# An output projection started on half its input, late steps moved inside the chunk, a copy moved from ScalarE to VectorE

**Profile.** How to read it: one execution, slowest core, us unless ns; L and a number is a source line. 1 busy time by engine, 2 the same in 40 slices (tenths; PEclk the granted TensorE clock), 3 DMA queues, 4 the chain that set the end, 5 groups by cost and what they waited for, 6 DMA issues and landing times.

```text
span 4157.8 us, 61566 instructions; the slowest of 8 cores (4139.5 to 4157.8 us)
## 1 busy us (share of the span) xinstructions
PE 3315.3 (80%) x21768; PEld 1991.4 (48%) x21768; DVE 1385.1 (33%) x2034; ACT 1552.7 (37%) x2577; POOL 130.7 (3%) x213
## 2 busy tenths in 40 slices
PE   0877778778787877433489999999999999999997
PEld 0444444444444444201155666656656566565664
DVE  0344444444444454388821111111111111111111
ACT  0233333333333333288843333333333333333332
POOL 0000000000000000000000000000000000000000
PEclk9999899888998898655589999999999999999998
DMA  6222222222222222233301100010000100001000
GB/s 114 58 71 72 72 72 71 72 72 72 71 72 72 72 76 67 76 107 104 106 31 36 36 31 31 31 36 36 31 31 31 41 32 31 31 31 41 31 31 21
DMA packets 77971, 231.30 MB, mean 56 GB/s; under 512 B 7760, under 2 KB 24400, under 8 KB 77664
## 3 DMA queue, kind: packets, MB, share of 16 engines
q1 hardware_dynamic: 36944, 136.90, 10.4%
q0 software_dynamic: 40736, 90.46, 8.4%
HBM read 185.65 MB, written 67.11 MB: 61 GB/s over the span
## 4 chain that ended last, share of the span: by engine, by line
PE 64%; ACT 14%; DVE 11%; issue 5%; DMA 4%; ACTq 0%; DVEq 0%; SPq 0%; POOL 0%; POOLq 0%
PE pH L955 19%; PE pA L937 10%; PE pB L937 10%; PE pR L275 5%; PE pOA L401 4%; PE pOB L401 3%; PE pR L298 3%; PE pD L275 2%; PE pD L298 2%; DVE osq L360 2%; ACT x_fm L919 2%; ACT h L944 2%; DVE rowsA L325 1%; DVE o2f_sb L391 1%; ACT out L839 1%
## 5 line engine op out<-in xcount | busy, mean ns | idle before, releaser
L955 PE MATMUL pH<-WpjT,h 128*128 128x512 bf16 x4096 | 1092.1, 391 | 40.4 <-ACT h L944 40.4
L937 PE MATMUL pA<-x_fm,WfcT 128*128 128x256 bf16 x4096 | 568.1, 285 | 93.9 <-ACT x_fm L919 93.9
L955 PEld LDWEIGHTS pH<-WpjT,h 128*128 128x128 bf16 x4096 | 403.9, 100 | 353.1 <-issue 96.9
L937 PE MATMUL pB<-x_fm,WfcT 128*128 128x256 bf16 x4096 | 566.4, 284 | 0.0
L937 PEld LDWEIGHTS pA<-x_fm,WfcT 128*128 128x128 bf16 x4096 | 414.1, 102 | 275.9 <-issue 123.1
L937 PEld LDWEIGHTS pB<-x_fm,WfcT 128*128 128x128 bf16 x4096 | 415.8, 102 | 170.4 <-issue 7.2
L944 ACT ACTIVATE h<-pA,bfc_sb 128x256 bf16<-128x256 f32 x512 | 242.7, 474 | 642.8 <-PE pA L937 638.7
L944 ACT ACTIVATE h<-pB,bfc_sb 128x256 bf16<-128x256 f32 x512 | 242.8, 474 | 562.4 <-PE pB L937 555.4
L1006 DVE TENSOR_TENSOR r<-pH,x1tm 128x512 f32<-128x512 f32 x128 | 88.6, 692 | 992.3 <-PE pH L995 982.3
L275 PE MATMUL pR<-x_fm,WqT 128*128 128x512 bf16 x768 | 186.9, 400 | 111.0 <-DMA x_fm<-xT 109.8
L401 PE MATMUL pOA<-WoT,o2f_sb 128*128 128x512 bf16 x512 | 153.8, 454 | 65.1 <-DVE o2f_sb L391 65.1
(11 more groups left out here) (166 smaller groups left out, 3901.0 us busy)
## 6 DMA issues: line engine op xcount, KB each, us to landing
x_tm<-x SPq DMA_DIRECT2D x16, 2048.0 KB, 9.4
x1tm<-x1s SPq DMA_DIRECT2D x32, 1024.0 KB, 4.9
y<-out POOLq DMA_DIRECT2D x64, 512.0 KB, 3.2
x1s<-x1o POOLq DMA_DIRECT2D x60, 512.0 KB, 3.9
wst_sb<-wfcT SPq DMA_DIRECT2D x32, 512.0 KB, 4.5
x_fm<-xT POOLq DMA_DIRECT2D x16, 1024.0 KB, 10.5
wst_sb<-wprojT SPq DMA_DIRECT2D x32, 512.0 KB, 3.7
wstg<-wfcT SPq DMA_DIRECT2D x32, 512.0 KB, 4.1
```

The costliest lines, as they stand in the source:

```text
L937: e.matmul(p[:, 0:T2], WfcT[:, d_ * FF + f_ * 128:d_ * FF + f_ * 128 + 128], x1_fm[:, d_ * T2:(d_ + 1) * T2], start=(d_ == 0), stop=(d_ == ...
L955: e.matmul(pH[ii * 2 + hf][:], h1_sb[bb][:, ii * 128:ii * 128 + 128], WpjT[:, f_ * D + hf * 512:f_ * D + hf * 512 + 512], start=(f_ == 0), ...
```

**Starting point.**

- time, median of 2 runs: 4170.59 us (4158.63 to 4182.55)
- profiled execution, its own time: 4159.42 us
- its span, slowest core: 4157.8 us
- busy TensorE (matmul): 3315.3 us, 80%
- busy ScalarE: 1552.7 us, 37%
- busy VectorE: 1385.1 us, 33%
- chain that ended last: PE 64%, ACT 14%, DVE 11%, issue 5%, DMA 4%

**Computes.**

```python
# attention, per chunk and head
scores = mask * (q @ k.T)
o      = q @ state + scores @ v
state  = state + k.T @ v
o      = rmsnorm(o / max(abs(sum(q * cumsum(k))), 1))
x      = layernorm(x + o @ Wo.T)
# feed-forward: Wq = round(W / scale) * scale, scale = max|W| / 127
h = gelu(x @ Wq_fc.T + b_fc + 2 * (x @ A_fc.T) @ B_fc.T)
y = layernorm(x + h @ Wq_proj.T + b_proj + 2 * (h @ A_proj.T) @ B_proj.T)
```

**Patch.** Four edits. The output projection's 16 matmuls are reordered, so that the 8 that read the first half of `o2f_sb` (copied by ScalarE) stand ahead of the wait for the second half (copied by VectorE). The last tile's four stores of `x1s` are issued by GpSimd, as those of the other tiles are. The late step is emitted behind the two mask operations of a chunk, and so ahead of the state copy and of the chunk's output copies, and no longer behind them. The second half of a quantization job's LoRA copy goes from ScalarE to VectorE.

```diff
                     P.wait("tensor", fr["pZ"])
-                    P.wait("tensor", fr["pSA"])
                     P.wait("tensor", fr["pOA"])
                     P.wait("tensor", fr["pOB"])
                     for half, po in [(0, pOA), (1, pOB)]:
-                        for h in range(H):
+                        for h in range(4):
...
-                                          start=(h_ == 0), stop=(h_ == 7)))
+                                          start=(h_ == 0), stop=False))
+                    P.wait("tensor", fr["pSA"])
+                    for half, po in [(0, pOA), (1, pOB)]:
+                        for h in range(4, H):
...
+                                          start=False, stop=(h_ == 7)))
...
-                    eng, qs = (("sync", "ld") if t == NT1 - 1
-                               else ("gpsimd", "gd"))
-                    P.wait(eng, t_x1)
-                    t_st = P.op(eng, qs, lambda e: e.dma_start(
+                    P.wait("gpsimd", t_x1)
+                    t_st = P.op("gpsimd", "gd", lambda e: e.dma_start(
...
                 m1 = P.op("vector", "ve", lambda e: e.tensor_tensor(
                     sTm_sb[:, 512:1024], pSB[:], mask4[:], OP.mult))
                 fr["pSA"], fr["pSB"] = m0, m1
+                if late_steps:
+                    late_steps.pop(0)()
...
                 fr["pD"] = dn_toks[ic]
-                if late_steps:
-                    late_steps.pop(0)()
...
-            ev1 = P.op("scalar", "ac", lambda e, bb=b:
-                       e.copy(lora_sb[bb][:, 512:1024], pU2[:]))
+            P.wait("vector", tk)
+            P.wait("vector", qstate["lora"][b])
+            ev1 = P.op("vector", "ve", lambda e, bb=b:
+                       e.tensor_copy(lora_sb[bb][:, 512:1024], pU2[:]))
```

More of the change, by code:

```diff
@@ L402, in f @@
                                           WoT[:, h_ * D + hf * 512:h_ * D + hf * 512 + 512],
-                                          start=(h_ == 0), stop=(h_ == 7)))
+                                          start=(h_ == 0), stop=False))
+                    P.wait("tensor", fr["pSA"])
+                    for half, po in [(0, pOA), (1, pOB)]:
+                        for h in range(4, H):
+                            P.em("tensor", lambda e, p=po, h_=h, hf=half:
+                                 e.matmul(p[:], o2f_sb[:, h_ * 128:h_ * 128 + 128],
+                                          WoT[:, h_ * D + hf * 512:h_ * D + hf * 512 + 512],
+                                          start=False, stop=(h_ == 7)))
                     t_wo = P.close("tensor", "pe")
```

**After the run.** New time over old: 0.9901, so faster.

The changed kernel takes 0.9901 of the time before, 95% interval 0.9874 to 0.9927, so it is about 1% faster. Its median is 4122.1 us (12 runs, 4108.79 us the lowest), against 4182.55 us for the kernel before (11 runs, 4148.65 us the lowest). Both sets hold some runs in which one die ran at a lower clock; the ratio leaves those out.

What follows compares the result with a forecast made beforehand. A TensorE, VectorE and ScalarE loop was taken to bound the attention pass, nearly full VectorE and ScalarE the quantization. Terms -32 -39 -5 +33 +4 sum to -39 us, from 4170.6 to about 4132 us; range 4095 to 4167 us.

Steps and rivals of the forecast that it cites:

- Starting the projection on the first half: Output projection, attention pass: TensorE starts on ScalarE's half of the copy, gaining 0.5 us at each of 64 projections, -32 us.
- Normalization out of the way of the ktm copies: Attention pass: 1.24 us ScalarE normalization moved behind the ktm copies, about 1.3 us for two of four chunks per tile, -39 us.
- The statistics step: Attention pass: delays the first chunk's state copy some 2.2 us, frees the second chunk's masks about 2.5 us; -5 us at most.
- The late steps in sum: Attention pass: moved normalization, -39 us, together with the moved statistics operations, -5 us at most.
- VectorE fills the period and ScalarE's relief gains nothing: Quantization: one more VectorE copy in each of 64 jobs, +51 us of work, partly absorbed by waits; +24 to +38, taken +33 us.
- Last stores through GpSimd: Path between the passes: the last four stores go through GpSimd's queue, whose stores land later, +4 us.
- lower granted clock: Attention pass: its gains end in other waits or lower clock, quantization's +38 and stores' +4 us stay, about 4205 us.

**Why the prediction was right.**

The forecast was a time 39 us shorter, which is a ratio of 0.991 and 4132 us; measured were a ratio of 0.9901 (0.9874 to 0.9927) and a median of 4122.1 us. The main cause of the gain is that TensorE waits less in the attention pass: its waits there fell from 353.4 to 279.1 us in the mean of the eight cores, by 74 us, and the pass shortened by 75 us. The quantization gave 34 us of that back. With its copy alone put back on ScalarE, the changed kernel took 0.9819 of the time before. The ratio is the better measure of the forecast: the 4170.6 us that it starts from are a median of two executions, and the lowest of the kernel before took 4148.65 us.

Point by point:

- **Starting the projection on the first half: 0.5 us x 64, 32 us forecast.** Right. The wait before it went from 66.1 to 32.5 us in the mean of the cores. What remains is the wait for ScalarE's half.
- **Normalization out of the way of the ktm copies (the copies of the transposed k): 39 us forecast.** Right for that wait and too high for the pass. With the four outputs moved alone, the wait for the ktm copies fell from 134.7 to 95.5 us, by 39.2 us, but the next wait, for VectorE's state copy, grew by 9.8 us, and all waits together fell by 29.9 us. The forecast had no term for this.
- **The statistics step: a delay of 2.2 us in one chunk, a little more gained in the next, 5 us in sum.** The delay is in the trace as 2.1 us. The gain was put too low: the waits in the second chunk fell by 3.1 us a tile and not by 2.5, and moving this step as well took 12.8 us more off all waits than moving the outputs alone. As whole kernels the two can't be told apart (0.9952 and 0.9951).
- **The late steps in sum: 44 us forecast.** With them alone moved, the waits fell by 42.7 us. The sum is right because the two errors, 9 us too much and 8 us too little, cancel; that is luck.
- **The quantization: VectorE fills the period and ScalarE's relief gains nothing, +33 us.** Right, +34.3 us. The 64 copies brought VectorE 44.3 us of work and 13.4 us of idle time ahead of them (7 us was forecast for the gaps). Of these 57.7 us, 22.9 went into waiting that VectorE lost before a job's first operation (34.5 to 11.6 us), and 34.8 us are left. A job went from 5.11 to 5.67 us. ScalarE waits 82.5 us for VectorE in the stretch, which shows who sets the pace.
- **Last stores through GpSimd: +4 us.** Right, a little less; the crossing between the passes went from 29.8 to 32.8 us. Each of the four stores landed 2.9 us after its issue in place of 2.6 us, and the second pass's first load was issued 15.2 us after the first of the last outputs and not 12.2 us after it, in the mean of the cores. All kernels with the old stores have about 12.2 us here. The edit was not run alone.

The section "Optimizing Scalar/DVE Operations" of the page "Perfetto Trace Analysis" of the Trainium skill says that work can be offloaded to ScalarE where VectorE is saturated. The runs agree: in the changed kernel VectorE had 11.6 us of waiting left before the first operations of 64 jobs, and with the copy handed back to ScalarE the stretch was 34 us shorter. In the kernel before, VectorE had about 0.5 us of waiting per job (34.5 us over 64), too little for the copy.

The forecast treated the terms as a plain sum, and named lower granted clock as the way in which it could fail. (It gave 4205 us for that case; its own terms, 4170.6 with 38 for the quantization and 4 for the stores, make 4213.) For the whole change the sum held, since the granted clock of the pass stayed (0.882 before, 0.883 after). The forecast had no reason why it should, and for the parts the sum did not hold. The late steps moved alone saved 42.7 us of waits and shortened the pass by 16.3 us; the split projection alone saved 43.0 us and shortened it by 26.7 us. In both, the same matmuls ran at a lower mean clock, 0.869 and 0.856, and took 26 and 16 us longer. So the waits were understood, and that all of them turned into time was luck as well. Why the clock fell with either edit alone and not with both is open.

**What to carry to other kernels.**

When an engine's queue holds a long instruction that nobody waits for ahead of one that the bottleneck waits for, move it to where that engine idles, and look which wait comes next: here 9.8 of 39.2 us came back as a wait for another engine. When a bottleneck waits for two halves made by two engines, let it start on the half that comes first. Before a copy is moved between two engines, compare the idle time of the receiver per iteration with the length of the copy plus its gap: 0.5 us of waiting does not hold 0.8 us of work. Where a stretch runs at a changing clock, as this attention pass does, the gain of an edit measured alone may be well off what it gives beside others.

**What was not expected of the hardware.**

TensorE's granted clock moves between 1.2 and 2.4 GHz six to eight times in each tile of this pass, and its mean depends on the order of the work in a way that the sum of the waits does not show. Means over the eight cores for the attention pass:

| kernel | TensorE's waits, us | granted clock | pass, us |
|---|---|---|---|
| before | 353.4 | 0.882 | 1618.8 |
| late steps alone | 310.8 | 0.869 | 1602.5 |
| four outputs alone | 323.5 | 0.874 | 1599.0 |
| split projection alone | 310.4 | 0.856 | 1592.1 |
| all but the quantization copy | 275.5 | 0.883 | 1540.9 |
| the whole change | 279.1 | 0.883 | 1544.0 |

This is no accident of the profiled executions. The clock of the whole kernel, in the mean of the executions that the ratios use (3 to 10 of each), was 0.887 before, 0.881 with the late steps alone, 0.884 with the outputs alone, 0.877 with the projection alone and 0.886 with all but the quantization copy.

Where in a tile the low level falls can be read from the clock's record, folded over 13 tiles and eight cores. In the first 28 us of a tile's period, counted from the first transposition of its first chunk, TensorE was at the low level for 14.5 us before, 16.3 us with the late steps alone, 18.5 us with the projection alone and 16.8 us after. In the other part, which has the projections, it was 7.7, 8.7, 8.7 and 4.4 us. So the whole change loses a little clock in the chunks and wins it back in the projections; each edit alone loses in both places. The page "TensorE: Matmul & The Clock Gate" of the Trainium skill says, under "What's actually happening", that the clock is gated by how busy the engine has been. The means don't follow that in a simple way here: the kernel with the projection alone split waits 43 us less than the one before and has the lower clock, 0.856 against 0.882.
